# First group of a gated-recurrence and mixture-of-experts layer: modulation read from PSUM, two engines on the row scalings, weight splitting by kind, an on-chip broadcast of one gate, and an earlier LayerNorm for the second group

## What was changed

- x of group 1 is loaded ahead of W_ugg, and W_ugg comes in three loads, one for each kind (g_in, u, g_out), each with a semaphore of its own. The high and low parts are made kind by kind, and PE's first slice waits for each kind's parts when it comes to that kind.
- In group 0, ACT scales two of the four row tiles in LayerNorm and in the RMS normalisation, and DVE the other two.
- In group 0, DVE adds sa straight from PSUM, in two halves; the copy of sa to SBUF follows. ACT's squares of the first half start at the first half.
- ga of batch 0 is broadcast by PE into PSUM, copied by ACT and guarded on DVE over 128 partitions; its round trip through DRAM falls away for that batch. The guards of the other modulation rows, and with them their way through DRAM, come after the first slice's scan.
- LayerNorm statistics of group 1 are woven with the low parts of the last two kinds and with ga's guard, ahead of the first scan; ACT scales group 1's rows ahead of the first output gate.
- rsqrt has one Newton step and a combined polynomial step of seven instructions in the place of three Newton steps of nine, everywhere in the kernel where it is used.

The declarations of semaphores are cut; all else is shown.

```diff
...
@@ -245,8 +246,8 @@
         def mod(b, n):
             return mb[:, b % 3, n * D:(n + 1) * D]
 
-        def kinds_of(part):
-            return slice(0, H) if part == 0 else slice(H, 4 * H)
+        def kind_columns(q):
+            return slice(KINDS[q][1] * H, (KINDS[q][1] + 1) * H)
 
         def routing(g):
             return tp[0 if g < NG - 2 else 1]
@@ -401,16 +402,19 @@
             e.dma_start(wat[:, :, 0:H], W_K.rearrange("(c p) n -> p c n", p=128)).then_inc(S["wk_loaded"], 16)
             e.dma_start(wmod_sb[:, :, 512:1536], wmod[:, 512:1536].rearrange("(c p) n -> p c n", p=128))\
                 .then_inc(S["wmod2_loaded"], 16)
-            e.dma_start(wat[:, :, H:4 * H], W_ugg.rearrange("(c p) n -> p c n", p=128)).then_inc(S["wugg_loaded"], 16)
+            e.dma_start(xb[1][:, :, :], rows(x_rows, 1)).then_inc(S["x_loaded1"], 16)
+            for q in range(1, 4):
+                c0 = (KINDS[q][1] - 1) * H
+                e.dma_start(wat[:, :, kind_columns(q)], W_ugg[:, c0:c0 + H].rearrange("(c p) n -> p c n", p=128))\
+                    .then_inc(S[W_LOADED[q]], 16)
             e.dma_start(wo[:, :, :], W_out.rearrange("(c p) n -> p c n", p=128)).then_inc(S["wout_loaded"], 16)
             e.dma_start(wg[:, :, 0:E], Wg.rearrange("(c p) n -> p c n", p=128)).then_inc(S["gate_loaded"], 16)
             e.dma_start(bgb[:, :], bg.partition_broadcast(128)).then_inc(S["gate_loaded"], 16)
-            e.dma_start(xb[1][:, :, :], rows(x_rows, 1)).then_inc(S["x_loaded1"], 16)
             e.dma_start(xb[2][:, :, :], rows(x_rows, 2)).then_inc(S["x_loaded2"], 16)
             e.wait_ge(S["mod_guarded"], 1)
             e.dma_start(modd, modr).then_inc(S["mod_written"], 16)
             e.wait_ge(S["mod_written"], 16)
-            e.dma_start(mb[:, 0, 2 * D:6 * D], modd[0, 2 * D:6 * D].partition_broadcast(128))\
+            e.dma_start(mb[:, 0, 3 * D:6 * D], modd[0, 3 * D:6 * D].partition_broadcast(128))\
                 .then_inc(S["mod_loaded0"], 16)
             for b in range(1, 3):
                 e.dma_start(mb[:, b, :], modd[b, :].partition_broadcast(128)).then_inc(S[f"mod_loaded{b}"], 16)
@@ -422,7 +426,7 @@
             e.dma_start(Xd[SPARE:SPARE + 128, D:DW], prem[:, 0, :]).then_inc(S["pads_zeroed"], 16)
             e.dma_start(b2e[:, :], b2[0:1, :].rearrange("e d -> (e d)").partition_broadcast(128))\
                 .then_inc(S["b2_loaded0"], 16)
-            e.wait_ge(S["w_low"], 4)
+            e.wait_ge(S["w_low"], 8)
             load_w1(0)
             load_w2(0)
 
@@ -613,9 +617,15 @@
                     beside(g - 2, 2)
                 e.tensor_tensor(hg, hg, bc(mod(b, 0), 4), ALU.add).then_inc(S["h_ready"], 1)
 
+            def gate_made(b):
+                if b == 0:
+                    e.wait_ge(S["ga_made"], 1)
+                else:
+                    e.wait_ge(S[f"mod_loaded{b % 3}"], 16 * (b // 3 + 1))
+
             def gate_wout(b):
                 e.wait_ge(S["wout_loaded"], 16)
-                e.wait_ge(S[f"mod_loaded{b % 3}"], 16 * (b // 3 + 1))
+                gate_made(b)
                 past(e, "projected", 8 * (b - 1))
                 e.tensor_tensor(wog[b % 2][:, :, :], wo[:, :, :], bc(mod(b, 2), 4), ALU.mult)\
                     .then_inc(S["wout_gated"], 1)
@@ -623,7 +633,9 @@
             def gate_h(g):
 
                 b = g // 2
-                e.wait_ge(S[f"mod_loaded{b % 3}"], 16 * (b // 3 + 1))
+                gate_made(b)
+                if g == 0:
+                    e.wait_ge(S["xn_half"], 1)
                 e.wait_ge(S["xn_ready"], g + 1)
                 e.wait_ge(S[X_LOADED[g % 3]], 16 * (g // 3 + 1))
                 hg = hb[g % 4][:, :, :]
@@ -632,6 +644,8 @@
 
             def ln2_modulate(g):
                 b = g // 2
+                if b == 0:
+                    e.wait_ge(S["mod_loaded0"], 16)
                 e.wait_ge(S["x2_scaled"], g + 1)
                 hv = h2all[:, 4 * g:4 * g + 4, 0:D]
                 link(e, e.tensor_tensor(hv, hv, bc(mod(b, 4), 4), ALU.mult), "pool_own")
@@ -778,9 +792,9 @@
 
         def act_program(e):
             due, grow, _, tile_begins, loops_begin = counter(e, "act", ("layer1_done", "layer2_done", "rows_turned", "rows_low"))
-            def weights_high(part, k):
-                cols = kinds_of(part)
-                e.wait_ge(S[("wk_loaded", "wugg_loaded")[part]], 16)
+            def weights_high(q, k):
+                cols = kind_columns(q)
+                e.wait_ge(S[W_LOADED[q]], 16)
                 e.wait_ge(S["scale_made"], 1)
                 e.activation(WH[:, k, cols], wat[:, k, cols], ACT.Copy, scale=sv[:, k:k + 1]).then_inc(S["w_high"], 1)
 
@@ -791,23 +805,25 @@
             def ln1_scale(g):
                 e.wait_ge(S["x_stats"], g + 1)
                 past(e, "x2_ready", g - 3)
-                for j in range(4):
+                for j in range(4 if g else 2):
                     i = e.activation(hb[g % 4][:, j, :], xb[g % 3][:, j, :], ACT.Identity,
                                      scale=rsn[:, g % 2, 0, j:j + 1], bias=rsn[:, g % 2, 1, j:j + 1])
                 i.then_inc(S["x_scaled"], 1)
 
             def ln1_square(g):
-                e.wait_ge(S["h_ready"], g + 1)
+                e.wait_ge(S["h_ready" if g else "h_half"], 1 + g)
                 past(e, "rms_ready", g - 1)
                 past(e, "h_squared", g)
                 for j in range(4):
+                    if g == 0 and j == 2:
+                        e.wait_ge(S["h_ready"], 1)
                     i = e.activation(sqj[:, j, :], hb[g % 4][:, j, :], ACT.Square, accum_out=ss[:, g % 2, j:j + 1])
                 i.then_inc(S["h_squared"], 1)
 
             def ln1_xn(g):
                 e.wait_ge(S["rms_ready"], g + 1)
                 past(e, "xn_turned", 2 * g)
-                for j in range(4):
+                for j in range(4 if g else 2):
                     i = e.activation(xnb[:, j, :], hb[g % 4][:, j, :], ACT.Copy, scale=rin[:, g % 2, j:j + 1])
                 i.then_inc(S["xn_ready"], 1)
 
@@ -900,16 +916,24 @@
             ln1_scale(0)
             weights_high(0, 0)
             weights_high(0, 1)
+            ln1_square(0)
             mod_rows(0)
-            ln1_square(0)
             weights_high(1, 0)
             weights_high(1, 1)
+            mod_rows(1)
             ln1_xn(0)
-            mod_rows(1)
+            weights_high(2, 0)
+            xn_high(0)
             mod_rows(2)
-            xn_high(0)
+            weights_high(2, 1)
+            weights_high(3, 0)
+            weights_high(3, 1)
+            e.wait_ge(S["ga_raw"], 1)
+            e.activation(mod(0, 2), yb[1][:, 0:D], ACT.Copy).then_inc(S["ga_copied"], 1)
             for g in range(NG):
                 gates_in(g, 0)
+                if g == 0:
+                    ln1_scale(1)
                 if g >= 2:
                     h2t_copy(g - 2)
                 gate_out(g, 0)
@@ -920,9 +944,7 @@
                     e.wait_ge(S["hx_ready"], NG - 1)
                     for q in range(4, 8):
                         split_high(e, 0, q)
-                if g == 0:
-                    ln1_scale(1)
-                elif g + 2 < NG:
+                if 0 < g < NG - 2:
                     ln1_scale(g + 2)
                 gates_in(g, 1)
                 gate_out(g, 1)
@@ -1029,16 +1051,18 @@
             def main_part(g, hc, part):
                 n = 4 * g + hc
                 e.wait_ge(S["xn_low"], 2 * g + 2)
-                e.wait_ge(S["w_low"], 4)
-                if n == 0:
-                    e.wait_ge(S["mod_copied"], 3)
-                    e.wait_ge(S["mod0_copied"], 2)
                 for q in range(2 * part, 2 * part + 2):
                     main_kind(g, hc, q)
 
             def main_kind(g, hc, q):
                 emptied, kind = KINDS[q]
                 past(e, emptied, 4 * g + hc)
+                if g == 0 and hc == 0:
+                    e.wait_ge(S["w_low"], 2 * q + 2)
+                    if q < 3:
+                        e.wait_ge(S["mod_copied"], q + 1)
+                    else:
+                        e.wait_ge(S["mod0_copied"], 2)
                 c0 = kind * H + hc * 128
                 for k in range(2):
                     for t, (a, b) in enumerate(((WH, xh), (WH, xl), (WL, xh))):
@@ -1196,6 +1222,10 @@
             for n in range(3):
                 if n == 1:
                     e.wait_ge(S["wmod2_loaded"], 16)
+                    for k in range(2):
+                        i = e.matmul(yb[1][:, 0:D], scT[:, k, 0:1].to_broadcast([128, 128]), wmod_sb[:, k, 2 * D:3 * D],
+                                     start=(k == 0), stop=(k == 1))
+                    i.then_inc(S["ga_raw"], 1)
                 for k in range(2):
                     i = e.matmul(mm[n][0:NB, :], scT[:, k, :], wmod_sb[:, k, n * 512:(n + 1) * 512],
                                  start=(k == 0), stop=(k == 1))
@@ -1327,10 +1357,13 @@
             def rsqrt(v, y, a):
```

(85 more changed lines are left out.)

## What the kernel has to compute

```python
mod = (silu(c) @ wmod).reshape(4, 6, 1, 256)            # c (4, 256), wmod (256, 1536)
sa, ca, ga, sb, cb, gb = (mod[:, i] for i in range(6))
ga = (2 * (ga >= 0) - 1) * maximum(abs(ga), 0.25)       # gb likewise
h = layernorm(x) * (1 + ca) + sa
norm = linalg.norm(h, axis=-1) * D ** -0.5              # D = 256, H = 512
xn = rms_scale * h / (norm + 1e-8) * split_scale
K = sigmoid(xn @ W_K)
u, g_in, g_out = split(xn @ W_ugg, 3)
u = u * sigmoid(g_in) * (1 - K)
s_t = K_{t-1} * s_{t-1} + u_t                           # associative scan over the sequence
x = x + ga * ((s * sigmoid(g_out)) @ W_out + h)
h = layernorm(x) * (1 + cb) + sb
x = x + gb * moe(h)      # 8 experts, top 2, hidden 1024, tanh-gelu
```

## Baseline

| | before |
|---|---|
| median of 3 runs | 702.28 us (700.87 to 706.68) |
| the profiled execution, its own time | 704.17 us |
| its span in the trace | 702.1 us |
| PE busy | 671.8 us (96%) |
| PE weight loads busy | 616.5 us (88%) |
| DVE busy | 504.3 us (72%) |
| ACT busy | 416.5 us (59%) |
| POOL busy | 396.5 us (56%) |
| chain that ended last, by engine | PE 65%, DVE 9%, POOL 8%, issue 7%, DMA 6%, ACT 3% |

### Profiler output for the unedited kernel

The page is one execution under the profiler, slowest core; times in us unless marked ns, Lnnn a source line. Parts: engine busy times, 40 slices in busy tenths (PEclk is TensorE's granted clock), DMA queues, the critical chain, the costliest instruction groups (busy, mean ns, idle before and its releaser), DMA issues.

```text
span 702.1 us, 16034 instructions
## 1 busy us (share of the span) xinstructions
PE 671.8 (96%) x4794; PEld 616.5 (88%) x4794; DVE 504.3 (72%) x1752; ACT 416.5 (59%) x1067; POOL 396.5 (56%) x316
## 2 busy tenths in 40 slices
PE   5799999999999999989999999999999999999995
PEld 2588888788888888989999999999999999999994
DVE  4878798999988889777855476467875476485553
ACT  4555656555574656577655576566666576474642
POOL 2065555777768386476774456446656356373534
PEclk9799999999999999999999999999999999999998
DMA  8280111303011521446554464575754554644332
GB/s 303 88 290 0 61 62 42 117 17 116 32 61 44 169 85 39 125 80 178 121 105 74 72 137 76 120 169 150 171 94 75 149 113 93 165 76 78 62 61 40
DMA packets 50219, 72.14 MB, mean 103 GB/s; under 512 B 5998, under 2 KB 42076, under 8 KB 50144
## 3 DMA queue, kind: packets, MB, share of 16 engines
q0 software_dynamic: 16384, 26.93, 21.1%
q1 hardware_dynamic: 33760, 44.32, 20.1%
HBM read 48.32 MB, written 23.01 MB: 102 GB/s over the span
## 4 chain that ended last, share of the span: by engine, by line
PE 65%; DVE 9%; POOL 8%; issue 7%; DMA 6%; ACT 3%; DVEq 0%; SPq 0%; POOLq 0%; ACTq 0%
PE yb L1181 19%; PE mm L1045 18%; PE mm L1154 13%; PE yb L1070 6%; DMA out_x<-ysb,tokb 3%; POOL out_x L700 2%; POOL gbr L695 2%; PE tp L1154 2%; PE yb L1154 2%; POOL disp_x L658 2%; DMA gbr<-mod_rows,xm 2%; PE tp L1145 2%; PE tp L1060 1%; DVE ob L1408 1%; PE mm L1161 1%
## 5 line engine op out<-in xcount | busy, mean ns | idle before, releaser
L700 POOL DMA_INDIRECT out_x<-ysb,tokb x66 | 105.9, 1605 | 152.0 <-DVE ysb L1660 110.8
L967 ACT ACTIVATE hh<-mm,vT 128x256 fp32r<-128x256 f32 (+1 forms) x222 | 105.8, 476 | 121.4 <-PE mm L1154 114.2
L1181 PE MATMUL yb<-SH,hh 128*128 128x256 f32 x528 | 152.1, 288 | 4.4 <-DVE hl L1631 4.3
L1181 PE MATMUL yb<-SL,hh 128*128 128x256 f32 x528 | 147.1, 279 | 0.0
L1181 PE MATMUL yb<-SH,hl 128*128 128x256 f32 x528 | 147.0, 278 | 0.0
L1631 DVE TENSOR_TENSOR hl<-mm,hh 128x256 fp32r<-128x256 f32 (+1 forms) x222 | 89.0, 406 | 50.7 <-ACT mm L968 47.1
L1154 PE MATMUL mm<-fh,SH 128*128 128x256 f32 x396 | 111.3, 281 | 0.1
L1154 PE MATMUL mm<-fl,SH 128*128 128x256 f32 x396 | 110.3, 278 | 0.5 <-issue 0.5
L1154 PE MATMUL mm<-fh,SL 128*128 128x256 f32 x396 | 110.1, 278 | 0.0
L1045 PE MATMUL mm<-xh,WH 128*128 128x512 f32 x256 | 107.5, 420 | 1.6 <-DVE xl L1387 1.4
L1181 PEld LDWEIGHTS yb<-SH,hh 128*128 128x128 f32 x528 | 99.5, 188 | 6.4 <-DVE hl L1631 5.2
(11 more groups left out here) (276 smaller groups left out, 1486.2 us busy)
## 6 DMA issues: line engine op xcount, KB each, us to landing
xin<-disp_x SPq DMA_DIRECT2D x72, 132.0 KB
wraw<-in_L_ffn_W SPq DMA_DIRECT2D x8, 1024.0 KB
h2all<-in_L_ffn_W SPq DMA_DIRECT2D x8, 1024.0 KB, 5.7
xb<-in_L_attn_x SPq DMA_DIRECT2D x8, 512.0 KB, 4.3
out_x<-x2b SPq DMA_DIRECT2D x8, 512.0 KB, 4.2
mb<-mod_rows SPq DMA_DIRECT2D x3, 768.0 KB, 6.3
wraw<-in_L_attn_W_ugg SPq DMA_DIRECT2D x1, 1536.0 KB, 11.6
gbr<-mod_rows,xm POOLq DMA_INDIRECT x72, 3.7
```

The source lines that it names most:

```text
L700: e.indirect_dma_start(out=out_rows, out_offset=bass.IndirectOffsetOnAxis(ap=tokb[:, j:j + 1], axis=0), in_=ysb[:, j, :], in_offset=None, ...
L967: e.activation(hh[:, f, c_], u, ACT.Gelu_apprx_tanh, bias=bias)
L1181: i = e.matmul(yb[0][:, j * D:(j + 1) * D], a[:, f, j * 128:(j + 1) * 128], b[:, f, :], start=(f == 0 and j == 0 and t == 0), stop=(f == N ...
```

## Timing with the edit

Change in run time: +1.3%.

The changed kernel took 711.31 us (median of 10 runs, 707.58 to 713.82) against 702.40 us (699.75 to 706.68, 10 runs) of the kernel before, measured beside it: a ratio of 1.0126, 95% interval 1.0100 to 1.0153. It is slower, by 8.9 us. The profiled execution of it took 707.88 us, at the lower end of its spread, and that of before 704.17 us, above its median, so the two traces end only 4 us apart.

A forecast was written before the change was run, and what follows sets the result against it. The start was taken as bound by a DVE and ACT chain to the first projection, the rest by PE. Gains of 3.5, 1 to 2 and 0.3 us, less 1 to 2, made about 3 us: 699.3 us, between 696.3 and 702.2.

The forecast's parts named there:

- The addition of sa 1.4 us sooner: At the kernel's start, reading sa from PSUM and splitting the scaling brings the addition, done at 15.28 us, 1.4 us forward.
- the RMS chain from about 15.0 us: Before the first projection, the RMS chain begins near 15.0 us instead of 17.55 us, as squares no longer await a copy.
- the first projection near 22.2 us: PE's first projection, at 25.69 us before, could start near 22.2 us, 3.5 us sooner.
- PE stands 1 to 2 us for the last two low parts: In the first slice, PE waits 1 to 2 us for low parts that DVE now makes after PE has started.
- A shorter pause may give back 1 to 2 us of half clock: The first matmuls ran at granted clock 0.50; a shorter pause before them may give back 1 to 2 us.
- The sum is about 3 us: All terms at the kernel's start together make the whole kernel about 3 us faster.
- plus 0.3: The earlier group 1 removes a PE wait of about 0.3 us.
- The rest of the kernel, bound by PE, is left as it is.: Beyond the start, the kernel is bound by PE and the change leaves it as it is.
- The slower end: Woven DVE work holds the last two low parts and first scan back over 4 us, PE at half clock: about 704 us.

## Review

### Why the prediction was wrong

The prediction was 699.3 us with a range of 696.3 to 702.2 us, a gain of 3 us; measured were 711.3 us, a loss of 8.9 us.

The main cause: the change moved the guards of the modulation rows (ten small DVE instructions on SBUF) behind the first scan, and there they run while GpSimd modulates group 1. Each of four of them stood until a GpSimd tensor operation of 2.4 to 2.6 us had ended, so the guards took 10.2 us instead of 2.6 us. The second scan came that much later, PE waited 6.5 us for it and then ran twelve matmuls at half clock for another 2.2 us. With one wait added, which keeps GpSimd still while the guards run, and with every engine's order unchanged, the guards took 2.6 us and the kernel 703.9 us, 0.9996 of before (0.9969 to 1.0023), instead of 1.0126.

Point by point:

- *The addition of sa 1.4 us sooner, the RMS chain from about 15.0 us, the first projection near 22.2 us.* Right: 13.83 us for the end of the addition (15.28 before), 15.00 us, and 21.83 us. This part of the sum was even a little small, 3.9 us measured for 3.5 us.
- *PE stands 1 to 2 us for the last two low parts.* Right: 1.30 and 0.39 us, 1.7 us in all.
- *A shorter pause may give back 1 to 2 us of half clock.* Right in kind: in the stretch from 25 to 30 us the granted clock is 1.00 (2.4 GHz) where it was 0.50 (1.2 GHz). The 24 matmuls of the first slice took 8.4 us before and, without the 1.7 us of stops, 6.2 us now, so this term was 2.2 us. By the first matmul of the second slice PE was 4.4 us ahead (29.68 us against 34.09 us), more than the whole forecast gain.
- *The sum is about 3 us.* The terms named (3.5 us, less 1 to 2, plus 1 to 2, plus 0.3) give 2.8 to 4.8 us, so 3 us was taken from the low end. That is not what failed: 4.4 us was measured for this stage.
- *"The rest of the kernel, bound by PE, is left as it is."* This is the step that failed. It took PE's start for the whole question and gave no price to the guards in their new place, though the diff puts them between two scans. PE can run ahead of the scans only as far as its PSUM banks reach: it came to the third slice's u, and stopped, at 42.6 us, with the second scan not yet begun. What DVE does between two scans is on the path there.
- *Durations read from the rows of before.* The moved and added work was priced as it ran when GpSimd was idle. Beside GpSimd the same instructions took several times as long: 2.58 and 2.62 us instead of 0.41 us for two of the guards, and 2.29 us instead of 0.16 us for one rsqrt step of group 1's statistics, which ran beside the scaling of W_out and held the first scan, at a price of 2 us for PE. With this second collision taken away too, by one more wait that holds the scaling of W_out back until these statistics are done, the kernel took 701.8 us, 0.9973 of before (0.9953 to 0.9992). So with both collisions away there is a gain, if a smaller one than forecast.
- *The slower end was named as woven DVE work that holds the first scan back by over 4 us, 704 us.* That DVE work would hold a scan back was right; the place and the reason were not. The woven work lost 2.1 us ahead of the first scan, all of it in one instruction held by GpSimd, and PE did not stay at half clock there; the large delay was at the second scan, in work that the sentence did not count.
- Nothing was forecast of the queue of SyncE. The guards gate the modulation rows' way through DRAM, and group 3's x load stands behind that: issued at 57.3 us, it made DVE wait 3.9 us and PE 1.8 us. With the load issued first the kernel took 708.0 us, 1.0080 of before (1.0052 to 1.0108), instead of 1.0126.

The losses of PE in the trace sum up: 4.4 us ahead, then 2.6 + 6.5 + 2.2 + 1.8 us lost, gives 8.7 us behind, where the traces show 8.5 us at group 1's first product with W_out. The medians differ by 8.9 us. The two traces themselves end only 4.0 us apart, since the expert stage, from the first expert matmul on, took 418.4 us in the one and 422.8 us in the other; what shortened it is open.

What could have been seen ahead: in the kernel before, a TENSOR_SCALAR on 128x4 elements at 45.86 us took 1.25 us where its like takes 0.17 us, and ended at 47.11 us, when the GpSimd operation running since 44.68 us did (47.08 us). The timeline of the kernel before, GpSimd and then DVE:

```profile
44.68 2.40 POOL L631 TENSOR_TENSOR hb<-hb,xb 128x1024 f32<-128x1024 f32 x1
...
45.86 1.25 DVE L1328 TENSOR_SCALAR nt<-nt 128x4 int32<-128x4 int32 x1
...
47.62 0.17 DVE L1328 TENSOR_SCALAR nt<-nt 128x4 int32<-128x4 int32 x1
```

The Trainium skill states the rule on its page "SBUF — State Buffer", in the section "SBUF: two separate sides": a GpSimd operation and a DVE operation that needs the port pair which the two share exclude each other for a whole instruction, and the one that starts second blocks. This case's traces agree, with 2.58 us instead of 0.41 us for a guard.

### What to carry to other kernels

When small DVE work on SBUF is moved, ask what GpSimd runs at the new place and time: a duration read where GpSimd was idle is a lower bound for the kinds of instruction that were held here, and of a row of small instructions several can each wait out a GpSimd operation, as four of the ten guards did. An engine that is made to start sooner (here GpSimd, whose modulation of group 1 came 2.8 us sooner) can do harm if it lands on such a chain; one wait that orders the two took the time here from 1.0126 to 0.9996 of before. And follow every semaphore that moved work releases: a DMA queue passes the delay on to all that stands behind it.

### What the runs showed of the hardware

Which DVE instructions are held was not expected to be so sharply divided. Beside the GpSimd operations from 38.55 to 45.78 us, DVE's work with one operand in PSUM kept its usual time (the kernel with one wait):

```profile
38.64 0.70 DVE L1446 TENSOR_TENSOR mm<-mm,sgi 128x512 f32<-128x512 f32 x1 [0.21 <-DVE x2b L1407]
39.44 0.70 DVE L1449 SCALAR_TENSOR_TENSOR mm<-kb,mm 128x512 f32<-128x512 f32 x1
40.17 1.22 DVE L1452 TENSOR_TENSOR_SCAN ob<-kb,mm 128x512 f32<-128x512 f32 x1
41.42 0.69 DVE L1457 TENSOR_TENSOR og<-ob,mm 128x512 f32<-128x512 f32 x1
42.03 0.14 DVE L1459 COPY cy<-ob 128x1 f32<-128x1 f32 x1
...
45.72 1.39 DVE L1371 BATCH_NORM_STATS2 bst<-xb 128x6 f32<-128x256 f32 x4
47.04 1.22 DVE L1359 TENSOR_SCALAR nt<-nt 128x4 int32<-128x4 int32 x1
...
45.86 2.38 POOL L643 TENSOR_TENSOR hb<-hb,xb 128x1024 f32<-128x1024 f32 x1
```

The statistics, from SBUF to SBUF, ran through as well, while the TENSOR_SCALAR from SBUF to SBUF behind them stood until the GpSimd operation of 45.86 us ended at 48.24 us. The COPY of one column (128x1), also from SBUF to SBUF, took its usual 0.14 us beside a running GpSimd operation (41.02 to 43.43 us). Not everything that touches only SBUF is held, then. Held here were TENSOR_SCALAR, TENSOR_TENSOR and SCALAR_TENSOR_TENSOR with all operands in SBUF. Among these the size hardly matters: 4x256 and 128x4 elements both waited out what was left of 2.4 us. GpSimd itself was barely slowed, with 2.50 and 2.58 us beside the guards against 2.39 us.

PE lost its full clock after an idle stretch of 6.5 us in the changed kernel and of 5.4 us in the kernel with the guards ahead of the first scan, and kept it after one of 2.60 us at 32.6 us of the changed kernel (granted 1.00 from 30 to 40 us). Of two pauses of nearly one length, that of 2.66 us in the kernel with one wait (at 52.43 us) left the granted clock at 1.00 from 50 to 60 us, while that of 2.68 us in the kernel with both waits (at 50.29 us) was followed by 0.83 in the same stretch. The runs do not tell what sets the two apart.
